# Window attention on TensorE: each score product issued as two, one for each head of a pair

**Profile.** One profiled execution on the slowest core, in us unless ns is written; L12 is line 12 of the kernel. 1 busy time (PEld: TensorE's weight loads), 2 busy tenths in 40 slices (PEclk: granted clock), 3 DMA queues, 4 the chain that ended last, 5 costly groups with the idle time before them and its releaser, 6 DMA issues.

```text
span 2787.7 us, 76479 instructions
## 1 busy us (share of the span) xinstructions
PE 2615.0 (94%) x28138; PEld 2176.2 (78%) x28138; DVE 2267.2 (81%) x5003; ACT 2134.8 (77%) x3921; POOL 1369.2 (49%) x1322
## 2 busy tenths in 40 slices
PE   2999899999999999899979999999999999999999
PEld 2777777777777777699968888888888888888887
DVE  4888788878888888577778888888888888888885
ACT  1677677767776777455569999999999999999997
POOL 1445445545555555345525555555555555554554
PEclk9999999999999999899989999999999999999999
DMA  4222122212221111133301111111011111100000
GB/s 137 66 67 79 54 81 71 73 55 87 66 72 42 53 53 40 50 124 114 116 24 41 40 37 40 40 41 39 31 40 40 40 40 38 39 27 20 20 19 22
DMA packets 55758, 151.60 MB, mean 54 GB/s; under 512 B 6608, under 2 KB 20944, under 8 KB 55632
## 3 DMA queue, kind: packets, MB, share of 16 engines
q1 hardware_dynamic: 55632, 149.93, 16.7%
HBM read 98.52 MB, written 51.38 MB: 54 GB/s over the span
## 4 chain that ended last, share of the span: by engine, by line
PE 86%; ACT 6%; DVE 3%; issue 3%; DMA 1%; POOL 1%; SPq 0%; DVEq 0%; POOLq 0%; ACTq 0%
PE bank L1255 14%; PE bank L1257 14%; PE bank L1256 13%; PE bank L1487 12%; PE bank L1320 7%; PE bank L1308 7%; ACT prob L663 5%; PE bank L1408 5%; PE bank L1416 3%; PE bank L1334 3%; PE bank L1328 2%; PE bank L1244 2%; PE bank L1289 2%; PE bank L1304 1%; DMA ximg<-x_in 1%
## 5 line engine op out<-in xcount | busy, mean ns | idle before, releaser
L598 POOL TENSOR_TENSOR hl<-hf,hh 128x448 fp32r<-128x448 f32 x448 | 517.5, 1155 | 637.9 <-ACT hh L791 637.9
L1139 DVE SCALAR_TENSOR_TENSOR bank<-oring,dw,bank 128x448 f32<-128x448 f32 x896 | 614.8, 686 | 20.1
L1487 PE MATMUL bank<-hw,w 128*128 128x448 f32 x896 | 391.2, 538 | 0.0
L1255 PE MATMUL bank<-t1h,w_hi 128*128 128x448 f32 x896 | 364.9, 407 | 6.0 <-DVE t1l L1156 6.0
L788 ACT ACTIVATE hf<-bank,fc1b 128x448 f32<-128x448 f32 x448 | 282.5, 631 | 111.8 <-PE bank L1257 111.8
L1257 PE MATMUL bank<-t1l,w_hi 128*128 128x448 f32 x896 | 325.7, 364 | 0.0
L1256 PE MATMUL bank<-t1h,w_lo 128*128 128x448 f32 x896 | 323.0, 360 | 0.0
L1320 PEld LDWEIGHTS bank<-vx,prob 128*64 128x64 f32 x6272 | 205.8, 140 | 98.8 <-issue 83.5
L791 ACT ACTIVATE hh<-hf 128x448 fp32r<-128x448 f32 x448 | 259.2, 578 | 14.1
L782 ACT ACTIVATE hw<-bank,fc1b 128x448 f32<-128x448 f32 x448 | 265.9, 618 | 0.4 <-PE bank L1257 0.4
L663 ACT ACTIVATE prob<-bank 128x512 f32<-128x512 f32 x448 | 207.4, 549 | 75.9 <-PE bank L1308 75.9
(11 more groups left out here) (156 smaller groups left out, 6865.7 us busy)
## 6 DMA issues: line engine op xcount, KB each, us to landing
ximg<-x SPq DMA_DIRECT2D x112, 448.0 KB, 3.4
ximg<-x_in SPq DMA_DIRECT2D x56, 448.0 KB, 3.4
x<-ximg SPq DMA_DIRECT2D x56, 448.0 KB, 2.5
y_out<-yb SPq DMA_DIRECT2D x112, 224.0 KB, 1.9
xs<-x_in SPq DMA_DIRECT2D x42, 448.0 KB, 3.4
wm<-wm_in SPq DMA_DIRECT2D x1, 512.0 KB, 3.7
w1f<-w_in SPq DMA_DIRECT2D x1, 512.0 KB, 5.4
w<-w_in SPq DMA_DIRECT2D x1, 512.0 KB, 7.1
```

The costliest lines, as they stand in the source:

```text
L598: g.tensor_tensor(hl[:, k, :], hf[:, k % 2, :], hh[:, k, :].bitcast(F32), ALU.subtract).then_inc(hl_ready, 1)
L1139: m = d.scalar_tensor_tensor(acc, src, dw[:, k:k + 1], acc, ALU.mult, ALU.add)
L1255: mm(out, w[0], x[0], start=start, stop=False)
L1487: m = mm(out, w2[:, j, :], hw[:, WHOLE_J.index(j), :], start=first, stop=last)
```

**Starting point.**

| | before |
|---|---|
| time, median of 3 runs (lowest to highest) | 2789.6 us (2786.65 to 2791.28) |
| profiled execution, time / span | 2789.54 us / 2787.7 us |
| mean granted TensorE clock | 0.981 |
| TensorE matmul busy | 2615.0 us (94%) |
| TensorE weight load busy | 2176.2 us (78%) |
| VectorE / ScalarE / GpSimd busy | 2267.2 / 2134.8 / 1369.2 us |
| score products with keys as rows (line 1308), busy, records | 202.3 us, 6272 |
| line 1308, share of the chain that ended last | 7% |

**Reference program.**

```python
win = xb.reshape(B, H // w, w, W // w, w, C)
win = win.transpose(0, 1, 3, 2, 4, 5).reshape(-1, T, C)          # T = 64 tokens, C = 128
xn = (win - mu) * jax.lax.rsqrt(var + LN_EPS) * ln_gamma + ln_beta
qkv = xn @ w_qkv.T + b_qkv
q, k, v = (to_heads(q), to_heads(k), to_heads(v))                # 8 heads of 16 channels
scores = jnp.einsum('nhqd,nhkd->nhqk', q * scale, k)
attn = jax.nn.softmax(scores, axis=-1)
o = jnp.einsum('nhqk,nhkd->nhqd', attn, v)
```

**Patch.** In `score_cols` each product of 32 channels by 2 x 64 key columns becomes two products, each of 32 channels by the 64 key columns of one head, which write the lower or the upper 64 partitions of the bank. The moving operand (32 by 64 queries) is the same for both. The order becomes: window, head of the pair, strip.

```diff
                 for w in range(2 * GROUP_PAIRS[gg]):
-                    for j in range(QUADS):
-                        m = mm(bank[j][:, 64 * w:64 * w + 64],
-                               kx[quad_rows(j), gg, w, :, :].rearrange("p s k -> p (s k)"),
-                               qs[quad_rows(j), gg, w, :], start=False, stop=True, skip_group_check=True)
+                    for s in range(2):
+                        for j in range(QUADS):
+                            m = mm(bank[j][64 * s:64 * s + 64, 64 * w:64 * w + 64], kx[quad_rows(j), gg, w, s, :],
+                                   qs[quad_rows(j), gg, w, :], start=False, stop=True, skip_group_check=True)
                 m.then_inc(st_mm, 1)
```

**Outcome.** Faster: a run takes 1.2% less time than it did.

The changed kernel takes 2756.1 us (median of 4 runs, 2748.07 to 2760.2), the kernel before 2788.1 us beside it (2779.57 to 2791.28). The ratio is 0.9883, with a 95% interval of 0.9851 to 0.9914: 32 us or 1.2% faster. The profiled spans are 2758.4 and 2787.7 us, 29.3 us apart. From the first score product to the start of the last group's score products the traces show 1062.5 us after and 1091.8 us before, 29.3 us less again: all of it comes from the window attention, and the rest of the kernel is as long as it was.

What follows compares the result with a forecast made beforehand. The prediction put the score products on the window attention's chain of waits: 56 times 0.76 us saves 43 us, a tile-shape change may return some 6 us, giving 2753 us, range 2712 to 2815 us.

Steps and rivals of the forecast that it cites:

- the column halves overlap: Row maxima's products, same eight places: 24 take 0.37 us, 32 take 0.43 us, so both column halves of a strip run together.
- the burst is on the path in both kinds of group: Window attention: score products stand on the chain of waits, 1.84 us for 64 records and 1.34 us for 48.
- The mis-sized term: Score products, window attention: doubled records were to take 1.28 and 0.96 us, 0.56 and 0.38 us less.
- The 10 ns: New score products: 80 ns estimated on a column half, 10 ns per record over eight places.
- The change of tile shape between the selection products and the scores: Between these products in the window attention: may give back some 6 us of the gain.
- This cap: Wide group: VectorE had waited only 0.38 us, the exponentials 0.93 us for the scores; VectorE's wait limits the gain.

**Why the prediction was right, and where its terms were off.**

The main cause: the score products now run on eight places of the array instead of four. Before, the four strips loaded 128 columns together, streamed 64 columns together, and did these two in turn, 112 ns for four records. Now eight matmuls go out together, and twice the records take 1.375 instead of 1.686 us in a wide group and 1.036 instead of 1.239 us in a narrow one. With the same split products put on the lower half alone, four places, these bursts took 1.88 and 1.41 us and the kernel 2806.6 us, against 2756.1 us on eight places and some 2790 us before. So the shorter load by itself didn't pay for twice the records; the second half of the columns did. The Trainium skill states in "TensorEngine Tiling (Array Packing)", section "Key Properties", that different tiles can load weights and multiply in parallel. The trace agrees, with rounds of eight matmuls 58 ns apart early in the burst.

- That the column halves overlap was read from the row maxima's products, 8 more of which cost about 0.06 us. This was right, and the single starts show it.
- That the burst is on the path in both kinds of group was right. In the wide group the exponentials came 0.31 us earlier after the first selection product, and the next group began 0.31 us earlier; in the narrow group the value projection came 0.16 us earlier, and 0.16 us arrived.
- The mis-sized term was the burst: 0.56 and 0.38 us were to be saved, and 0.31 and 0.20 us were, from first to last start. One part lay in the base: the wide burst was taken as 1.84 us, a piece of the chain, and that piece holds the end of the last record too; from first to last start the burst took 1.69 us. The other part lay in the new pace, 10.8 ns measured against 10 ns estimated. 127 steps of 0.8 ns are 0.10 us in each wide burst. The last record's shorter end gave back 0.09 us in the wide group (first score to exponentials 2.03 to 1.63 us, 0.40 us).
- The 10 ns were also near for another reason than the one given. The estimate took 80 ns of load and stream on a place. With the same products on the lower half alone, four places, a round took 58 ns, since a load of 64 columns went on beside the stream; eight such places would give 7.3 ns, as the first 32 records nearly did (about 9 ns), and the rest of the burst took 11.4 ns each. Streaming half the queries left 10.0 ns, and visiting the places in another order left 10.8 ns. Something between loads and issue paces the records there; which, stays open.
- The change of tile shape between the selection products and the scores was put at 6 us for 112 groups, some 0.05 us each, with no row for its size. The first score product came 0.10 us later in both kinds of group, 11 us. With the selection products in the scores' own shape 68 ns of that went in wide groups and 85 ns in narrow ones, though there were twice as many of these products, and a strip took 18.47 instead of 18.61 us. The Trainium skill has it in "TensorEngine Tiling (Array Packing)", section "Key Properties", that a change of tiling mode drains the engine. The trace agrees in so far as the first score product comes 0.10 us later behind the change of shape; a drain as such no run here shows.
- VectorE, which takes up the row maxima behind the exponentials and had waited 0.38 us, was to cap the wide group's gain. This cap never came to bear, since only 0.31 us were there to pass on.

The forecast was 36 us less, the runs show 32 us. In steady strips it is 0.47 us, 26 us over 56 strips, where 0.65 us had been forecast (0.76 us less the shape change). Against these 26 us stand four holes in the score bursts of the changed kernel, 3.3 us in its profiled execution, which the kernel before doesn't have. The other 9 us or so of the 32 us go with the granted clock of TensorE and are no proven part of the mechanism. The four runs of the changed kernel had a mean granted clock of 0.985 to 0.991, and the 14 runs of the kernel before that list it had 0.977 to 0.985. Among the runs of the kernel before, the ones with the lower clock are the longer ones, by about 2 us for each 0.001 (2780.9 us at 0.985, 2799.5 us at 0.977). At 0.985 the changed kernel took 2760.2 us, 21 us less than the kernel before at the same clock, about what the strips and the holes make. Why the changed kernel ran at the higher clock is not shown; with half the queries streamed it was 0.981 to 0.984. So the mechanism was right, and that the number came out so near is luck in part: the burst's gain, forecast too large, met a higher clock that was not in the sum.

**What to carry to other kernels.**

A small f32 product that uses 32 rows and all 128 columns may gain by being split over column halves, even though that doubles the instructions, if both halves are kept busy; splitting it on one half alone lost. Take the pace of a burst from its starts, not from a piece of the chain divided by its records, since that piece holds the end of the last record too. Products just ahead that use another tile shape cost a wait on each burst (0.10 us here), so give neighbours the same shape where that costs nothing else.

**What the runs showed of the hardware that was not expected.**

On four strips, loads of 128 columns began only 56 ns after the matmuls ahead of them, while loads of 64 columns began 2 to 3 ns after them and added next to nothing to the round. The round fell from 112 to 58 ns with the same four places and the same stream.

At the lower clock a burst gains more, and how long that clock lasts is not the kernel's alone. Two windows of the kernel before, the first strip of the stage and the start of the thirteenth strip of the second image, ahead of which TensorE had stood idle for 2.45 us for the norm of the next image (us, then busy time and records of each engine, the granted clock, DMA share and GB/s):

```profile
62.10:79.00 16.90, 16.67 (x231) 14.04 (x231) 10.46 (x34) 8.05 (x13) 5.46 (x8) 0.51 0.18 54
577.50:591.00 13.50, 13.50 (x186) 10.97 (x185) 6.40 (x18) 6.73 (x12) 5.71 (x10) 0.51 0.01 2
```

and the same places in the kernel after:

```profile
60.00:66.60 6.60, 5.73 (x154) 4.99 (x155) 4.44 (x17) 2.46 (x5) 2.51 (x4) 0.50 0.24 72
66.80:79.00 12.20, 11.22 (x283) 8.88 (x281) 10.69 (x31) 8.85 (x16) 4.94 (x6) 1.00 0.14 42
561.80:565.00 3.20, 3.20 (x147) 2.57 (x145) 1.82 (x6) 1.71 (x3) 2.80 (x5) 0.50 0.02 5
```

With a granted clock of 0.50, the lower of the two levels (1.2 GHz), the first wide burst took 1.95 us after and 3.21 us before, 1.26 us less, against 0.31 us at the full clock. The lower clock lasted about 17 us there before and 7 us after, and the first two groups took 19.6 us instead of 25.1 us, 5.5 us less where a steady strip gained 0.47 us. But in the profiled execution with half the queries streamed the lower clock lasted 17 us at that place again, and in the one with all products on the lower half, which was slower, only 3 us. So these 5 us are not put down to the change.

The kernel after also has holes. Its chain of waits in the last strip of the second image (start, us, engine, tile, line, records):

```profile
582.31 1.35 PE bank L1309 x80
583.66 0.55 issue
584.21 0.48 PE bank L1309 x13
```

Four such holes, one in the last strip of each image, of 0.55 to 1.02 us between two starts, add up to 3.3 us; the kernel before has none in its score bursts at full clock. The program is longer (1.51 MB of instructions instead of 1.28 MB), and the traces point to the supply of instructions. Each of the four holes ends 1.38 to 1.53 us after a 16 KB packet of the queue that brings instructions (q8) had landed. The four other traces have eleven such holes, and each ends 1.37 to 1.55 us after such a packet, also where the hole lies elsewhere: with the selection products split (1.57 MB) there are two, of 1.92 and 2.12 us, in the second and the thirteenth strip of the first image. No run changed the supply alone, so that the cause is not proven.
